# Attention products laid out for column halves of PE, biases in the last channel, and one written list of steps

### What does this kernel compute?

```python
h = tok(x, outcomes, timestamps)                 # embedding rows, projection 66 -> 64, layer norm
h = h + L0_attn(layernorm(h)); h = h + L0_ffn(layernorm(h))
h = h + L1_attn(layernorm(h)); h = h + L1_ffn(layernorm(h))

# L0_attn, a scan over the tokens (n = 256):
x_t = 0.97 * x_state + relu(v @ Dx.T); x_t = x_t / max(sum|x_t|, 1e-12)
a_star = rho @ x_t
y_t = relu(_ln(a_star) @ Dy.T) * relu(x_t)
v_star = _ln(y_t @ E.T);  rho = 0.97 * rho + outer(_ln(v), x_t)

# L1_attn:
q, k, v = src @ Wq.T + bq, src @ Wk.T + bk, src @ Wv.T + bv
mask = ((q[:, :, 0] != 0) & (k[:, :, 0] != 0))[:, :, None]
prob = where(mask, softmax(where(mask, q @ k.T / 8, -1e9)), 0)
out = (prob @ v) @ Wo.T + bo

# L0_ffn, L1_ffn: 8 experts, top 2 by a gate, gelu; hidden 128 in layer 0 and 256 in layer 1
```

### Which lines change?

- Retention: A is made as channels by tokens, two sequences on each column half of PE, so its output is 128 partitions (two halves of 64 channels) by 256. T3, AT, RD3, SQ4 and RD4 go. HI3 and LO3 write the high and low part in that layout, and Y multiplies them in sixteen matmuls of 256 columns, each with one row half of PE. V gives channels by tokens in the same way. VC copies it and squares it, QS (GpSimd) adds both squares, SS sums them over channels with a matmul against `pick`, and T5 transposes V for H1.
- Attention of layer 1: the 64th channel of the normalized input is a constant 1, its weights are folded into the others (the channels sum to zero) and its place holds the bias, so QQ and KK only copy. VP and VB go: PX multiplies the normalized input by the probabilities, XC copies it, and OU multiplies by `wvo`, the product of Wv and Wo on a block diagonal. The mask is made by LV in one row and brought to the token partitions by LT, four matmuls with a single row.
- Order: PLAN and its lanes are replaced by ORDER, a written list of 4576 steps with the group of each. CH is split into CH and CI. RING is 15 instead of 14, z6 and coef have two buffers. Which pair p_h a U step takes is changed too.

```diff
-PLAN = """
-XS1:6 BN5:3 U:2b T6:5 WB0:5 L15:7 P11:7 D00:4 S:2 LG1:6 U16:7b C03:5 Z5:3 CH:2 P00:4 U02:4a L00:4 T4:3 VB:5 VP:5
...
+ORDER = """
+GA.0 FT.0 FT.1 GA.1 T1.0 XT.0 PR.0 FT.2 SQ1.0 RD1.0 RS1.0 H0.0 GA.2 BN2.0 T1.1 XT.1 PR.1 FT.3 SQ1.1 RD1.1 RS2.0 T1.2
...
+L16.31 P11.31 U17.31 C11.31 D14.31 L17.31 D15.31 P12.31 C12.31 D16.31 D17.31 P13.31 C13.31 TF1.31 H4.31 ST.31
 """.split()
-BEHIND = max(lane for _, lane in ROUND)
-RING = BEHIND + 2
+PAIR = {"U": 1, "Y": 0, "U00": 1, "U01": 1, "U02": 1, "U03": 0, "U10": 0, "U11": 0, "U12": 1, "U13": 0, "U14": 1,
+        "U15": 0, "U16": 1, "U17": 1}
+RING = 15
-ON_T = ("T1", "T2", "T3", "T4", "TF0", "T6", "PT", "T7", "TF1")
-ON_A = ("PR", "GR", "A", "V", "VP", "OU")
-ON_B = ("S", "G0", "QK", "SC", "G1")
+ON_T = ("T1", "T2", "T5", "T4", "TF0", "T6", "PT", "T7", "TF1")
+ON_A = ("PR", "GR", "A", "V", "PX", "OU")
+ON_B = ("S", "SS", "G0", "QK", "LT", "SC", "G1")
 def rounds(groups):
-    for turn in range(groups + BEHIND):
-        for step, lane in ROUND:
-            if 0 <= turn - lane < groups:
-                yield step, turn - lane
-        yield "END", turn
+    for n, item in enumerate(ORDER):
+        step, g = item.split(".")
+        if int(g) < groups:
+            yield step, int(g)
+        if n % 100 == 99:
+            yield "END", n
...
+                if step == "QS":
+                    own.wait_ge(moved_on["V"][0], moved_on["V"][1]["V", g] + 1)
+                    own.wait_ge(ss_psum, g)
+                    nc.gpsimd.tensor_tensor(sqs[:], sq4[:], sq3[:], ALU.add).then_inc(sqs_ready, 1)
...
+                if step == "Y":
+                    own.wait_ge(moved_on["A"][0], moved_on["A"][1]["A", g] + 1)
+                    for c in range(NCH):
+                        terms = [(wt, at) for at in (a_hi, a_lo) for wt in (w.dy_hi, w.dy_lo)]
+                        for n, (wt, at) in enumerate(terms):
+                            for half in range(2):
+                                rows_ = slice(half * D, half * D + D)
+                                last = nc.tensor.matmul(pair[:, half, c * HT:(c + 1) * HT], wt[rows_, c * P:(c + 1) * P],
+                                                        at[rows_, :], start=(n == 0), stop=(n == len(terms) - 1))
+                    last.then_inc(y_psum, 1)
...
                 if step == "A":
                     own.wait_ge(moved_on["GR"][0], moved_on["GR"][1]["GR", g] + 1)
-                    for j in range(G):
-                        last = nc.tensor.matmul(p_on["A"][:, j * D:(j + 1) * D], pm[:, j * P:(j + 1) * P], z2[q][:, j, :],
-                                                start=True, stop=True)
+                    for jj in range(2):
+                        for half in range(2):
+                            seq = 2 * jj + half
+                            last = nc.tensor.matmul(p_on["A"][half * D:half * D + D, jj * P:(jj + 1) * P], z2[q][:, seq, :],
+                                                    pm[:, seq * P:(seq + 1) * P], start=True, stop=True)
...
                 if step == "V":
                     own.wait_ge(moved_h[PAIR["Y"]], nth_h[PAIR["Y"]]["Y", g] + 1)
-                    for j in range(G):
-                        for c in range(NCH):
-                            last = nc.tensor.matmul(p_on["V"][:, j * D:(j + 1) * D], y[:, c, j * P:(j + 1) * P], w.et[:, c, :],
+                    for c in range(NCH):
+                        for half in range(2):
+                            last = nc.tensor.matmul(p_on["V"][half * D:half * D + D, 0:HT], w.et[:, c, :], y[:, half, c, :],
                                                     start=(c == 0), stop=(c == NCH - 1))
+                if step == "SS":
+                    own.wait_ge(sqs_ready, g + 1)
+                    for jj in range(2):
+                        last = nc.tensor.matmul(p_on["SS"][:, 2 * jj:2 * jj + 2], sqs[:, jj * P:(jj + 1) * P], w.pick[:],
+                                                start=True, stop=True)
+                if step == "T5":
+                    for jj in range(2):
+                        last = nc.tensor.transpose(p_t[:, jj * P:(jj + 1) * P], vt[:, jj * P:(jj + 1) * P], w.ident[:])
-                if step == "VP":
-                    for j in range(G):
-                        last = nc.tensor.matmul(p_on["VP"][:, j * (D + 2):(j + 1) * (D + 2)],
-                                                xa[:, j * P:(j + 1) * P].bitcast(F32), w.wv2[:], start=True, stop=True)
+                if step == "LT":
+                    own.wait_ge(lv_ready, g + 1)
                     for j in range(G):
+                        last = nc.tensor.matmul(p_on["LT"][:, j:j + 1], lv[:, j * P:(j + 1) * P], w.ones[0:1, 0:1],
+                                                start=True, stop=True)
+                if step == "PX":
+                    own.wait_ge(moved_t, nth_t["PT", g] + 1)
+                    own.wait_ge(z_ready[6], g + 1)
+                    for jj in range(2):
+                        for half in range(2):
+                            seq = 2 * half + jj
+                            last = nc.tensor.matmul(p_on["PX"][half * D:half * D + D, jj * P:(jj + 1) * P], z6[q][:, seq, :],
+                                                    pt[:, seq * P:(seq + 1) * P], start=True, stop=True)
                 if step == "OU":
-                    for j in range(G):
-                        last = nc.tensor.matmul(p_on["OU"][:, j * D:(j + 1) * D], pt[:, j * P:(j + 1) * P], vp[:, j, 0:D],
+                    own.wait_ge(moved_on["PX"][0], moved_on["PX"][1]["PX", g] + 1)
+                    for jj in range(2):
+                        last = nc.tensor.matmul(p_on["OU"][:, jj * P:(jj + 1) * P], pxt[:, jj * P:(jj + 1) * P], w.wvo[:],
                                                 start=True, stop=True)
...
+                if step == "VC":
+                    own.wait_ge(v_psum, g + 1)
+                    nc.scalar.activation(vt[:], p_on["V"][:, 0:HT], ACT.Identity)
+                    nc.scalar.activation(sq4[:], p_on["V"][:, 0:HT], ACT.Square).then_inc(moved_on["V"][0], 1)
...
+                if step == "VE":
+                    own.wait_ge(ss_psum, g + 1)
+                    nc.vector.tensor_scalar(ve[4][:], p_on["SS"][:, 0:G], 1.0 / D, EPS * EPS, ALU.mult,
+                                            ALU.add).then_inc(moved_on["SS"][0], 1)
...
+                if step == "LV":
+                    own.wait_ge(q_ready, g + 1)
+                    nc.vector.scalar_tensor_tensor(lv[:], qt[0:1, :], 0.0, kt[0:1, :], ALU.not_equal, ALU.mult).then_inc(lv_ready, 1)
...
                 if step == "CO":
-                    nc.vector.tensor_scalar(live[:], vp[:, :, D:D + 2], 0.0, None, ALU.not_equal).then_inc(d_own, own.one())
-                    own.done()
-                    nc.vector.tensor_tensor(inv[:], live[:, :, 0], inv[:], ALU.mult).then_inc(d_own, own.one())
-                    own.done()
-                    nc.vector.tensor_tensor(coef[:], live[:, :, 1], inv[:], ALU.mult).then_inc(coef_ready, 1)
+                    own.wait_ge(lt_psum, g + 1)
+                    own.done()
+                    nc.vector.scalar_tensor_tensor(coef[q][:], p_on["LT"][:, 0:G], 0.0, inv[:], ALU.not_equal,
+                                                   ALU.mult).then_inc(moved_on["LT"][0], 1)
```

More of the change, by code:

```diff
@@ L21 @@
 GT = G * P
+HT = GT // 2
 L = P + 1
@@ new lines @@
+Z6.12 D02.13 FT.21 GT0.14 U00.14 ET.18 LT.11 L03.13 RS7.10 PT.11 P02.13 GD0.14 ST.8 CO.11 PC.11 D10.9 C01.13 Z7.10
+HI6.12 SQ1.19 T5.15 L00.14 S.17 LO6.12 WB0.14 D11.9 C02.13 U14.9 HB.12 U15.9 P10.9 L14.9 H1.15 D12.9 HI7.10 L15.9
+BN5.15 LO7.10 T6.12 U16.9 CH.17 RS5.15 XA.12 D13.9 L16.9 T7.10 RD1.19 P11.9 RS1.19 U17.9 XS1.10 CI.17 D14.9 L17.9
+C11.9 H0.19 U10.10 R1.17 BN2.19 QK.12 L10.10 D15.9 Z5.15 R2.17 V.16 QQ.12 P12.9 HI5.15 KK.12 U11.10 C12.9 VC.16 LV.12
+D03.13 QS.16 L11.10 X.17 U01.14 LO5.15 T4.15 SS.16 L01.14 PX.11 VE.16 P03.13 XS0.15 RS4.16 G1.10 XC.11 U.18 LG1.10
@@ new lines @@
+HI5.23 LO5.23 T7.18 OU.19 P13.16 XS1.18 U13.17 EX.20 X.25 C13.16 D00.21 TF1.16 U02.21 H4.16 SS.24 O.19 PT.20 L02.21
+VE.24 GR.25 BN7.19 RS4.24 L13.17 RS7.19 P00.21 LT.20 PM.25 U.26 PC.20 CO.20 D01.21 Z7.19 RU.26 A.25 P01.21 HI7.19
+G1.18 HI3.25 LO7.19 T5.24 U03.21 LG1.18 C01.21 D02.21 L03.21 LO3.25 H1.24 U00.22 TH1.18 P02.21 T4.23 Y.25 L00.22
+BN5.24 C02.21 G0.22 GT1.18 XS0.23 D03.21 RS5.24 U01.22 YM.25 GD1.18 PR.27 L01.22 P03.21 T1.29 FT.29 LG0.22 C03.21
+D10.17 SQ1.27 XT.29 WB1.18 U14.17 RD1.27 GA.31 TH0.22 Z5.24 TF0.21 L14.17 S.26 GT0.22 D11.17 HI5.24 U15.17 H2.21
@@ L225, in _setup @@
         (wqk2[D:P, 0:D], a["L1_attn_Wk"]), (wqk2[D:P, D:2 * D], a["L1_attn_Wk"]),
-        (w.bqk[0:D, :], col(a["L1_attn_bq"])), (w.bqk[D:P, :], col(a["L1_attn_bk"])),
+        (bqk[0:D, :], col(a["L1_attn_bq"])), (bqk[D:P, :], col(a["L1_attn_bk"])),
         (wo_n[:], a["L1_attn_Wo"]),
         (wvb[:, 0:D], a["L1_attn_Wv"]), (wvb[:, D:2 * D], a["L1_attn_Wv"]),
```

(111 more changed lines are left out.)

342 lines of the change are left out of this document (284 added, 58 removed).

### Where does the old version spend its time?

How to read it: one execution, slowest core, us unless ns; L and a number is a source line. 1 busy time by engine, 2 the same in 40 slices (tenths; PEclk the granted TensorE clock), 3 DMA queues, 4 the chain that set the end, 5 groups by cost and what they waited for, 6 DMA issues and landing times.

```text
span 1546.3 us, 25780 instructions
## 1 busy us (share of the span) xinstructions
PE 1366.3 (88%) x7648; PEld 888.8 (57%) x7648; DVE 1171.9 (76%) x4687; ACT 859.7 (56%) x1702; POOL 777.4 (50%) x945
## 2 busy tenths in 40 slices
PE   1257779999999999999999999999999999999987
PEld 1145556666665666566666666666666666666543
DVE  2245678888888888888888888888888888887662
ACT  0112345666656656666666666666566656666663
POOL 5423454655555455555555555565555455543331
PEclk9966889999999999999999999999999999999999
DMA  5001112322223123323223222333313212322222
GB/s 85 18 11 37 40 39 64 66 60 67 49 60 70 47 61 68 70 63 70 56 57 70 49 61 67 69 71 63 69 44 69 65 45 69 67 67 60 60 62 49
DMA packets 84222, 90.15 MB, mean 58 GB/s; under 512 B 42226, under 2 KB 45106, under 8 KB 84082
## 3 DMA queue, kind: packets, MB, share of 16 engines
q1 hardware_dynamic: 73122, 82.87, 24.0%
q0 software_dynamic: 4096, 4.20, 1.4%
q10 hardware_dynamic: 6864, 1.44, 0.7%
HBM read 83.04 MB, written 5.44 MB: 57 GB/s over the span
## 4 chain that ended last, share of the span: by engine, by line
PE 62%; DVE 24%; issue 4%; DMA 3%; POOL 2%; ACT 1%; SPq 0%; POOLq 0%; DVEq 0%; ACTq 0%
PE p_y L712 18%; PE p_h L596 13%; PE p_h L597 10%; PE p_a L645 4%; PE p_a L658 3%; DVE part L988 3%; DVE live L1019 2%; PE p_t L584 2%; PE p_a L615 2%; DVE s_b L876 2%; PE p_b L682 2%; DVE pm L902 2%; PE p_t L591 2%; DVE s_a L876 2%; DVE acc L988 1%
## 5 line engine op out<-in xcount | busy, mean ns | idle before, releaser
L811 ACT ACTIVATE hid<-p_h,f_b 128x512 f32<-128x512 f32 x768 | 477.9, 688 | 185.1 <-PE p_h L597 184.4
L573 POOL TENSOR_TENSOR acc<-acc,part 128x512 f32<-128x512 f32 x192 | 245.7, 1280 | 416.8 <-DVE part L988 416.8
L712 PE MATMUL p_y<-hid,f_w 128*64 128x512 f32 x1536 | 399.6, 621 | 50.7 <-DVE acc L988 38.1
L596 PE MATMUL p_h<-xs,f_w_hi 128*128 128x512 f32 x768 | 345.3, 450 | 7.6 <-ACT hid L811 7.5
L597 PE MATMUL p_h<-xs,f_w_lo 128*128 128x512 f32 x768 | 315.3, 411 | 0.0
L596 PEld LDWEIGHTS p_h<-xs,f_w_hi 128*128 128x128 f32 x768 | 150.1, 195 | 154.9 <-issue 69.1
L712 PEld LDWEIGHTS p_y<-hid,f_w 128*64 128x64 f32 x1536 | 85.5, 137 | 163.9 <-issue 90.3
L510 POOL TENSOR_TENSOR split<-z,split 128x256 fp32r<-128x256 f32 x128 | 93.6, 731 | 151.0 <-ACT split L745 151.0
L597 PEld LDWEIGHTS p_h<-xs,f_w_lo 128*128 128x128 f32 x768 | 152.2, 198 | 22.3
L863 DVE TENSOR_SCALAR z<-h_ring,st,rs 128x64 f32<-128x64 f32 x512 | 128.8, 315 | 44.4 <-POOL rs L560 39.1
L988 DVE SCALAR_TENSOR_TENSOR part<-p_y,f_b,wb 128x512 f32<-128x512 f32 x192 | 142.1, 740 | 21.0 <-PE p_y L712 20.7
(11 more groups left out here) (192 smaller groups left out, 2365.0 us busy)
## 6 DMA issues: line engine op xcount, KB each, us to landing
wb<-gates SPq DMA_DIRECT2D x128, 512.0 KB, 6.3
r_b<-norms SPq DMA_DIRECT2D x32, 258.0 KB, 3.0
gates<-gt SPq DMA_DIRECT2D x256, 4.0 KB
out<-h_ring SPq DMA_DIRECT2D x32, 128.0 KB, 6.5
xin<-in_L_tok_h_q,idx_all POOLq DMA_INDIRECT x128, 2.4
st_w1b<-in_L_ffn_W ACTq DMA_DIRECT2D x2, 512.0 KB
f_w<-in_L_ffn_W SPq DMA_DIRECT2D x3, 256.0 KB
st_w1a<-in_L_ffn_W SPq DMA_DIRECT2D x2, 256.0 KB
```

What stands on the lines that cost most here:

```text
L573: nc.gpsimd.tensor_tensor(acc[layer][q][:], acc[layer][q][:], part[layer][:, p % 2, :], ALU.add).then_inc(acc_ready[layer][p], 1)
L596: nc.tensor.matmul(dst, hi, moving, start=True, stop=False)
L712: last = nc.tensor.matmul(p_y[half * D:half * D + D, :], (w.f0_w2, w.f1_w2)[layer][:, 2 * p + half, c, :], hid[layer][:, s % (HID0, HID1)[ ...
L811: last = nc.scalar.activation(hid[layer][:, s % bufs, half, :], p_h[pair][:, half, :], ACT.Gelu, bias=(w.f0_b1, w.f1_b1)[layer][:, 2 * p + ...
```

### How fast was the old version?

| what | before |
| --- | --- |
| median of 3 runs | 1550.42 us (1547.05 to 1552.39) |
| profiled execution, its own time | 1547.99 us |
| its span | 1546.3 us |
| PE busy | 1366.3 us (88%), 7648 records |
| DVE (VectorE) busy | 1171.9 us (76%), 4687 |
| ACT (ScalarE) busy | 859.7 us (56%), 1702 |
| POOL (GpSimd) busy | 777.4 us (50%), 945 |
| mean granted clock of PE | 0.952 of full |

### What happened to the run time?

The edit saved 2.7% of the run time.

| what | before | after |
| --- | --- | --- |
| median | 1549.99 us of 4 runs | 1507.09 us of 4 (1503.89 to 1513.33) |
| ratio | | 0.9729, 95% interval 0.9692 to 0.9766 |
| span of the profiled execution | 1546.3 us | 1506.7 us |
| PE busy | 1366.3 us | 1365.2 us |
| PE not busy (span less busy) | 180.0 us | 141.5 us |

The kernel became faster by 2.7%. PE's busy time did not move; its idle time fell by 38.5 us, and the span by 39.6.

The account below looks back on a forecast made before the run. PE was taken as the limit of the steady stretch; 28 us from PE work, 5 from VectorE waits and 5 from the ramp made about 38 us, 1550 to 1512 us, 8 times in 10 between 1462 and 1552.

Parts of the forecast that it names:

- PE work: Steady stretch: changed matmul steps fall from 7.3 to 6.3 to 6.5 us, about 0.9 us a group, 28 us over 32 groups.
- A microsecond taken from PE in each group comes back 32 times: Steady stretch: PE, busy 380.67 of 400 us, is the limit, so a microsecond saved per group returns about 32 times.
- Y's sixteen products with half the rows run side by side: Retention's Y on PE: its two row halves run at the same time, so Y stays at 1.6 us.
- the danger that was named: Y's products run one after the other, 1.6 us more a group; with new waits about 1572 us; slower by over 0.3%: 0.14.
- VectorE gives 5 us: VectorE, at 83%, loses work; this pays only through shorter PE waits for p_y, perhaps 5 us in all.
- The ramp and the order: The written list starts several groups' token and retention steps before the first expert layer and ends with dense expert steps: 5 us.

### Why the prediction held in its time and not in its terms

Forecast were 1512 us (1462 to 1552) and a faster kernel; measured were 1507.09 us and a ratio of 0.9729. The time is right, but that the sum came within 5 us of it is luck in part: the term for PE's work is too large, the one for the order too small, and the clock is in none.

The main cause of the measured outcome is that a wait of PE that came back in nearly every group went away with the fixed round, and with it most of the time at half clock. In the kernel before, VectorE reached one operation of the retention's chain (on `s_b`) while GpSimd's addition of expert outputs ran, in 27 of 32 groups: it took 1.26 instead of 0.29 us and ended 0.15 us after the addition, and PE then stood for the results behind it. All 17 falls of the clock between 300 and 1400 us followed 2.9 to 4.0 us later. In the written list GpSimd holds the operation up in 5 groups. PE's waits for VectorE at the router products and expert outputs fell from 59.8 to 20.4 us, its idle time by 38.5 us of the 39.6 that the span lost, and its time at half clock from 148 to 91 us. The wait goes with the places of the steps and not with the products: with the new products at the old places the operation stayed long (1107 ns in mean, 1108 before) and these waits came to 168.9 us; with the old products in the written list it was short (350 ns) and the waits were 32.7 us.

That alone does not make a faster kernel. The old products in the list took 1613.94 us, and the new products in rounds 1798.28 us (old places) and 1596.37 us (places searched to suit them), all slower than before, through other waits; only the new products in the list written for them take 1507.09. No run takes this one wait away and leaves the rest, so that it is the main cause is read from the traces and not measured by itself. No run divides the 43 us between order and layout either, and a better round, or a list written for the old products, was not tried.

- **PE work, forecast 28 us.** This step failed. It took the busy time of each group of matmuls as the time that PE spends on it. Those times overlap: matmuls of 512 columns start 0.23 us apart while each is listed 0.40 us long. Counted from start to next start where nothing waits, the changed steps go from 5.92 to 5.50 us a group, 13 us in all. With their waits and the half clock they take 192.9 instead of 245.2 us of the span, the router products 37.3 instead of 68.5, and everything else 44 us more, as new short delays came in elsewhere.
- **A microsecond taken from PE in each group comes back 32 times, because PE is busy 95% of the steady stretch.** Not borne out. With 15 us of Y's products left out, the kernel took 1499.1 instead of 1507.09 us, about half by the medians and between nothing and 13 us by the intervals. Busy time at half clock and overlapped ends look full.
- **Y's sixteen products with half the rows run side by side.** Right: a pair starts every 0.12 us, half of the 0.23 us of a matmul of twice the columns. Y takes 1.15 us where it took 1.01, so it did not stay quite the same, but the danger that was named, Y run one after the other for 1572 us, did not come.
- **VectorE gives 5 us, through shorter waits for the expert outputs.** The place was right, the reason and the size were not: PE's waits there and at the router products fell by 39 us, and, as the traces have it, because VectorE was no longer held up, not because it had less to do. 38.4 us of VectorE work put back gave 1513.1 us, with overlapping intervals. The rows that left VectorE sum to 106 us (the test on vp alone 42.7), with 29 us new (LV 23.9, VE 4.8), and yet its busy time fell by only 20.5 us. Subtracting and scaling the rows of z went from 128.8 to 161.8 us for nearly the same elements. The test on vp took 1335 ns in mean for 8 elements a row, and 0.14 us at its shortest; in 27 of 32 groups it was longer, and each time it ended 0.03 to 0.17 us after an instruction of GpSimd that it had overlapped. So what such a row shows is mostly a wait inside the instruction. The Trainium skill says on its page "SBUF — State Buffer" (SBUF: two separate sides) that VectorE and GpSimd share a pair of ports, and that one instruction holds it alone to its end; an instruction of VectorE needs it in a two-port mode, or when it has two inputs in SBUF and GpSimd's reads SBUF too. The traces agree: the operation on `s_b` has two such inputs, and its 27 long uses ended 0.15 us after GpSimd's addition. That the rows of z grew for this reason is not shown in the same way, though each of their records over 0.45 us, 61 in the changed kernel and 3 before, overlaps an instruction of GpSimd, which was busy 44 us more.
- **The ramp and the order, forecast 5 us.** This term was far too small. Idle time of PE fell by 11.4 us in the first 300 us, by 8.5 us in the last 100 us, and by 18.6 us in between, where the prediction saw nothing for the order to gain.
- **The clock was in no term.** Its mean rose from 0.952 to 0.970. PE was busy in 127 of its 148 us at half clock before, and in 76 of 91 after. Half of that difference, some 25 us, is what the clock gave, an estimate. This and the 13 us of PE work together are about the whole of the 40 us. It is a second view of the same gain, not one to be added to the idle time: the visible idle time fell by 38.5 us, and busy time stayed equal because the faster and smaller work was made up by delays too short to show as idle time. The Trainium skill says on its page "TensorE: Matmul & The Clock Gate" (Part 1) that the throttled clock is the default and activity releases it; by that, a wait can cost more than its length, and the trace before agrees: waits of about 1.5 us just ahead of an expert product were followed by some 3 us in which matmuls start 0.42 instead of 0.23 us apart. Not every wait does this: with the new products in the searched round PE idled 31 of 400 us, more than the 19 before, at a clock of 0.99 instead of 0.97.

### What carries over to other kernels?

Count what a matmul costs from start to next start in the timeline, not from a group's busy time, and do not call PE the limit at 95% busy before a run with some of its work taken out has shown what comes back. Look for a row whose mean is far above its shortest time and see what the other engines do in it: in a fixed round such a collision comes back in every group. When the engines run in fixed order through a deep pipeline, a change of the steps and a change of their order can't be judged apart, as here: each alone was slower (by 3 to 16% and by 4%), both together 2.7% faster. A short wait that comes back in every round can be dearer than its length, as where the clock fell behind it here.

### What was not expected of the hardware?

- Waits of PE of 0.32 and 1.19 us, one soon after the other, were followed by about 3 us of full work at half clock.
- A VectorE operation of 0.29 us took 1.26 us when it started during a GpSimd addition, and ended 0.15 us after it, in 27 of 32 groups.
- Matmuls on the two row halves of PE, with 64 rows and 256 columns each, started in pairs 0.12 us apart, as fast for the work as full ones (0.23 us for 128 rows and 512 columns).
- Four F32 matmuls with one row and one column each (LT) took 0.98 us, as much as V with its four matmuls of 256 columns (0.96 us).
- VectorE needed 745 ns for 512 elements in a single partition (LV), as long as for 512 elements in 128 partitions (743 ns for the products of expert outputs).
